# A constant scale for the softmax's exp, and a later place for the low half of x

**Profiler page.** The page is one execution under the profiler, slowest core; times in us unless marked ns, Lnnn a source line. Parts: engine busy times, 40 slices in busy tenths (PEclk is TensorE's granted clock), DMA queues, the critical chain, the costliest instruction groups (busy, mean ns, idle before and its releaser), DMA issues.

```text
span 472.2 us, 7613 instructions
## 1 busy us (share of the span) xinstructions
PE 394.4 (84%) x2916; PEld 157.4 (33%) x2916; DVE 285.9 (61%) x558; ACT 361.3 (77%) x456; POOL 154.7 (33%) x216
## 2 busy tenths in 40 slices
PE   3897377788788888878896988888888989999995
PEld 3564312313123132111231311121113356666654
DVE  3999886545833418993134289939132295857665
ACT  1264079796989988989997799999999856556561
POOL 5559447513521114221120022020100245464562
PEclk9799559989999999999999999999999999999999
DMA  7400001100000000110000012101000000001011
GB/s 218 89 1 1 0 3 45 47 2 0 24 24 24 26 1 0 46 44 24 24 2 24 1 44 69 46 26 43 1 24 1 14 10 1 28 18 44 2 44 46
DMA packets 15563, 13.37 MB, mean 28 GB/s; under 512 B 6048, under 2 KB 12960, under 8 KB 15520
## 3 DMA queue, kind: packets, MB, share of 16 engines
q1 hardware_dynamic: 14272, 12.20, 8.2%
q10 hardware_dynamic: 1248, 0.59, 0.5%
HBM read 6.50 MB, written 2.10 MB: 18 GB/s over the span
## 4 chain that ended last, share of the span: by engine, by line
ACT 40%; PE 36%; DVE 12%; issue 8%; POOL 2%; DMA 1%; POOLq 0%; DVEq 0%; ACTq 0%
ACT probs L527 39%; PE pp L1098 11%; PE pp L1052 9%; PE pp L1035 5%; PE pp L1114 5%; PE pp L999 3%; POOL probs L461 2%; DMA x<-in_L_attn_x_dram 1%; DVE stats L575 1%; PE pp L964 1%; ACT stacks L301 1%; PE pp L1081 1%; DVE probs L796 1%; DVE nva L566 0%; DVE nvb L567 0%
## 5 line engine op out<-in xcount | busy, mean ns | idle before, releaser
L527 ACT ACTIVATE probs<-pp,escale 128x1024 f32<-128x1024 f32 (+3 forms) x320 | 284.0, 1037 | 23.8 <-PE pp L1035 23.7
L1052 PE MATMUL pp<-probs,vst 128*32 128x512 f32 (+3 forms) x1280 | 152.7, 548 | 4.5 <-POOL probs L461 3.5
L1035 PE MATMUL pp<-stacks 64*128 64x512 f16 (+3 forms) x640 | 107.0, 358 | 46.0 <-ACT probs L527 39.9
L461 POOL TENSOR_SCALAR_AFFINE_SELECT probs<-probs 128x256 f32<-128x256 f32 x128 | 62.8, 505 | 248.9 <-ACT probs L527 248.8
L1035 PEld LDWEIGHTS pp<-stacks 64*128 64x128 f16 x640 | 27.9, 93 | 182.6 <-ACT probs L527 153.5
L480 POOL TENSOR_TENSOR probs<-probs 128x512 f32<-128x512 f32 x28 | 42.7, 1524 | 35.7 <-ACT probs L548 35.6
L1098 PE MATMUL pp<-xh,qkv 128*128 128x512 f16 x128 | 48.5, 379 | 1.4 <-DVE probs L889 1.4
L1098 PE MATMUL pp<-xl,qkv 128*128 128x512 f16 x128 | 48.5, 379 | 0.0
L539 ACT ACTIVATE probs<-pp 128x512 f32<-128x512 f32 x32 | 19.1, 597 | 30.2 <-PE pp L1098 30.0
L1052 PEld LDWEIGHTS pp<-probs,vst 128*32 128x32 f32 x1280 | 25.5, 108 | 43.8 <-issue 29.5
L860 DVE COPY yraw<-pp 128x512 f32<-128x512 f32 x16 | 11.0, 690 | 47.8 <-PE pp L1052 47.8
(11 more groups left out here) (147 smaller groups left out, 399.4 us busy)
## 6 DMA issues: line engine op xcount, KB each, us to landing
x<-in_L_attn_x_dram SPq DMA_DIRECT2D x4, 512.0 KB, 9.7
w<-in_L_ffn_w_gate_up_dram SPq DMA_DIRECT2D x8, 256.0 KB, 2.7
ynum<-yraw SPq DMA_DIRECT2D x16, 128.0 KB, 2.7
yden<-yraw SPq DMA_DIRECT2D x16, 128.0 KB, 2.8
out_dram<-x SPq DMA_DIRECT2D x3, 512.0 KB, 3.0
w<-in_L_ffn_w_proj_dram SPq DMA_DIRECT2D x4, 256.0 KB, 2.8
out_dram<-x SPq DMA_DIRECT2D x4, 128.0 KB, 1.8
wqkv<-in_L_attn_Wq_dram ACTq DMA_DIRECT2D x1, 256.0 KB, 9.0
```

The costliest lines, as they stand in the source:

```text
L461: nc.gpsimd.affine_select(out=v, in_=v, compare_op=ALU.is_ge, fill=0.0, base=0, pattern=[[0, 2], [1, BLK]], channel_multiplier=-1).then_in ...
L527: nc.scalar.activation(probs_v[:, n % PRING, 2 * p:2 * p + 2, off:CH], pair(SLOT[("S", n, p)])[:, :, off:CH], ACT.Exp, scale=escale[:, 0:1 ...
L1035: ins = mm(pair(SLOT[u])[:, j, off:CH], kst[rows, i, BLK * s:BLK * (s + 1)], qst[rows, c % 2, RATIO // 2 * i + p, off:CH], start=True, sto ...
L1052: ins = mm(acc(i)[32 * r:32 * r + 32, off:CH], vst[:, s, i, :], probs_v[:, n % PRING, r, off:CH], start=s == 0, stop=n == LASTV[(c, i)])
```

**Starting point.**

- time, median of 3: 475.31 us
- the profiled execution's own time: 474.05 us
- its span: 472.2 us
- busy: PE, ACT, DVE, POOL: 394.4, 361.3, 285.9, 154.7 us
- exps (L527): 320, 284.0 us busy
- chain that ended last: ACT, PE, DVE, issue: 40%, 36%, 12%, 8%
- of it the exps alone: 39%
- first score matmul: at 61.74 us
- the first feed-forward matmuls on the chain: at 374.88 us
- POOL without work after the first chunk: 11.61 us, until 103.27 us
- PE in a step of that stage: for example 0.30 us idle between 208.45 and 210.46 us

**Computes.**

```python
xn = layernorm(x)
q_hat = q / (norm(q) + 1e-6);  k_hat = k / (norm(k) + 1e-6)
q_r = rope(q_hat * alpha[h] * sqrt(16));  k_r = rope(k_hat)
scores = q_r @ k_r.T / sqrt(16)             # causal
attn = softmax(scores);  y = (attn @ v) @ Wo + bo
h = silu(xn @ gate.T) * (xn @ up.T)         # ternary weights, F = 1024
out = x + y + rms_norm(h) @ proj.T
```

**Change tried.** The guard limits alpha to +-131008 and keeps the largest power of two not above max|alpha| (between 0.5 and 65535) in the tile kscale. k is multiplied by kscale in place of 2^14, q by alpha 2^14 / kscale, so the scores carry 2^14 whatever alpha is, and exp's scale is the constant 2^-14; the tile escale, its semaphore and the wait for it go. The exponent's shift by alpha, in the extra rows of qs, now goes with 2^15. POOL no longer makes xl ahead of all masks but after the masks of the first chunk's last step and the copies of v, ahead of adding the bias bo to the first chunk of x.

```diff
-            nc.gpsimd.memset(qs[:, :, HEADS:KSLOT, SPLIT:SPLIT + 3], float(2 ** UNIT))
+            nc.gpsimd.memset(qs[:, :, HEADS:KSLOT, SPLIT:SPLIT + 3], float(2 ** SHIFT))
...
             values(0)
             rope_block(0)
-            for c in range(NCH):
-
-                cols = slice(CH * c, CH * (c + 1))
-                pool.wait_ge(xh_ready, CH // (2 * BLK) * (c + 1))
-                nc.gpsimd.tensor_tensor(xl[:, :, cols], xT[:, :, cols], xh[:, :, cols], ALU.subtract).then_inc(xl_ready, 1)
+            pool.wait_ge(xh_ready, PAIRS)
...
                 if n == BPC * RATIO - 1:
                     for k in range(1, NCH):
                         values(k)
+                    for k in range(NCH):
+                        cols = slice(CH * k, CH * (k + 1))
+                        nc.gpsimd.tensor_tensor(xl[:, :, cols], xT[:, :, cols], xh[:, :, cols],
+                                                ALU.subtract).then_inc(xl_ready, 1)
...
-                    if n == 0:
-                        act.wait_ge(escale_ready, 1)
...
                         nc.scalar.activation(probs_v[:, n % PRING, 2 * p:2 * p + 2, off:CH],
                                              pair(SLOT[("S", n, p)])[:, :, off:CH], ACT.Exp,
-                                             scale=escale[:, 0:1]).then_inc(probs_ready, 1)
+                                             scale=2.0 ** -RAW).then_inc(probs_ready, 1)
...
             def guard():
 
+                link(nc.vector.tensor_scalar(alpha[:, :], alpha[:, :], ALPHA_MAX, -ALPHA_MAX, ALU.min, ALU.max))
...
-                link(nc.vector.tensor_scalar(ainv[:, :], amax[:, :], -1.0, 2.0 ** -60, ALU.mult, ALU.max))
-                link(nc.vector.tensor_single_scalar(escale[:, :].bitcast(i32), ainv[:, :].bitcast(i32), 0x7f800000,
+                link(nc.vector.tensor_scalar(ainv[:, :], amax[:, :], -1.0, 0.5, ALU.mult, ALU.max))
+                link(nc.vector.tensor_scalar(ainv[:, :], ainv[:, :], 65535.0, None, ALU.min))
+                link(nc.vector.tensor_single_scalar(kscale[:, :].bitcast(i32), ainv[:, :].bitcast(i32), 0x7f800000,
                                                     ALU.bitwise_and))
-                link(nc.vector.tensor_scalar(ainv[:, :].bitcast(i32), escale[:, :].bitcast(i32), -1.0,
-                                             float((254 + UNIT) << 23), ALU.mult, ALU.add))
-                nc.vector.tensor_scalar(escale[:, :], escale[:, :], 2.0 ** (-2 * UNIT), None,
-                                        ALU.mult).then_inc(escale_ready, 1)
-                nc.vector.memset(asc[:, HEADS:QKH], float(2 ** UNIT))
+                link(nc.vector.tensor_scalar(ainv[:, :].bitcast(i32), kscale[:, :].bitcast(i32), -1.0,
+                                             float((254 + RAW) << 23), ALU.mult, ALU.add))
+                nc.vector.tensor_copy(asc[:, HEADS:QKH], kscale[:, 0:1].broadcast_to([128, GROUPS]))
                 nc.vector.tensor_scalar(asc[:, 0:HEADS], alpha[:, :], ainv[:, 0:1], None, ALU.mult)
-                link(nc.vector.tensor_scalar(ash[:, :], ash[:, :], ainv[:, 0:1], None, ALU.mult))
+                link(nc.vector.tensor_scalar(ash[:, :], ash[:, :], 2.0 ** (RAW - SHIFT), None, ALU.mult))
```

More of the change, by code:

```diff
@@ L22 @@
 KSLOT = HEADS + 2 * GROUPS
-UNIT = 14
+RAW = 14
+SHIFT = 15
+ALPHA_MAX = 131008.0
 LAG = 2
@@ L116, in layer_kernel @@
         asc = sb("asc", [128, QKH], f32)
-        escale = sb("escale", [128, 1], f32)
+        kscale = sb("kscale", [128, 1], f32)
         ainv = sb("ainv", [128, 1], f32)
@@ L240, in layer_kernel @@
         big_ready = sem("big_ready")
-        escale_ready = sem("escale_ready")
         gate_psum, up_psum = sem("gate_psum"), sem("up_psum")
@@ L764, in row_maxima @@
                             dve.wait_ge(rm_done, g * (RATIO * BPC) + i * BPC + (base + tb + 2))
-                            then(nc.vector.tensor_scalar(parts[:, 0:1], m[:, 0:1], 2.0 ** -UNIT, None, ALU.mult))
-                            then(nc.vector.scalar_tensor_tensor(out=m[:, 1:2], in0=m[:, 0:1], scalar=2.0 ** -UNIT,
+                            then(nc.vector.tensor_scalar(parts[:, 0:1], m[:, 0:1], 2.0 ** -SHIFT, None, ALU.mult))
+                            then(nc.vector.scalar_tensor_tensor(out=m[:, 1:2], in0=m[:, 0:1], scalar=2.0 ** -SHIFT,
                                                                 in1=parts[:, 0:1], op0=ALU.mult, op1=ALU.subtract))
```

**Forecast.** The prediction took the start, up to the first scores at 61.7 us, and the attention to about 374 us, paced by ScalarE's exps, as what matters. Sum: 475.3 - 6.5 - 20 = about 448 us, range 440 to 457.

**After the run.** The kernel now needs 5.8% less time.

The changed kernel takes 447.47 us (median of four runs, 446.64 to 449.45) against 475.53 us for the kernel before on the same chip: a ratio of 0.9419, 95% interval 0.9383 to 0.9454. The profiled execution took 446.64 us, its span is 444.8 us.

The account below looks back on a forecast made before the run.

Parts of the forecast that it names:

- The exps' price: Attention: reading scale from a tile costs each exp 0.07 to 0.10 us of pace, 22 to 32 us over 320 exps.
- Three quarters of it on the path: Attention: some steps are PE's or POOL's, so three quarters of ScalarE's saving shortens the kernel, 20 us.
- The start: Before the first scores: four DVE operations on qs stop crawling beside POOL's xl, 6.8 us less 0.3 for the guard: 6.5 us.
- The 1.8 us expected of them: Before the first scores: the four DVE operations on qs should need about 1.8 us with POOL quiet, instead of 8.6.
- xl behind the first chunk's masks: POOL after the first chunk's masks: xl's 9.15 us fit its pause, x plus bias needed some 15 us later; counted nothing.
- The room: POOL behind the first chunk's masks: it idles 11.6 us before the next mask, where xl's 9.15 us land.
- The way to the other side: Exp's length not the scale's, and xl with bias sum overruns POOL's 11.6 us pause, stalling DVE: about 477 us; slower 0.03.

**Why the prediction was right in its sum, and which of its steps were off.**

The kernel came out at 447.47 us where 448 was forecast; the terms of the forecast's sum, 475.3 - 6.5 - 20, give 448.8. The main cause is exp's scale: back to back, an exp that reads its scale from a 128x1 tile takes its turn every 0.997 us, one with a constant scale every 0.905 us. With the scale alone put back into a tile the kernel took 468.23 us, 20.8 us more. The second cause is xl: with xl alone put back ahead of the masks it took 455.03 us, 7.6 us more.

- **The exps' price, forecast as 0.07 to 0.10 us of pace each, in all 22 to 32 us on ScalarE.** The size held: 0.092 us in the middle of a pass by the exps' starts, 0.088 by PE's steps, and 27.0 us less busy time over the 320 exps (284.0 to 257.0). That the time goes into reading an operand from a tile is shown from the other side: with a constant scale but the bias read from a tile of zeros, the kernel took 467.33 us at the old pace of 1.99 us per step of two exps. The working behind the size was off in two places that offset each other, which is luck. It put about 0.15 us of an exp's length down to the scale, because a 128x512 exp outlasts copies and squares of that size; measured on exps that start behind a wait, the scale's reading is 0.09 us (1.11 to 1.02 us for 128x1024). And it took something off because part would be hidden back to back; nothing was, the pace fell by the same 0.09 us. The Trainium skill, "ScalarE: Activation LUTs", section "What ACT_TABLE_LOAD costs", gives about 93 ns for each 128x1 pointer operand; the trace agrees with 88 to 92 ns of pace.
- **Three quarters of it on the path, 20 us.** The attention stage fell by 19.75 us, 0.73 of the 27.0. The rest did not vanish but became waiting: ScalarE's idle time ahead of its exps rose from 23.8 to 30.7 us, nearly all of it released by PE's score matmuls, while PE's idle time ahead of those fell from 46.0 to 27.9 us. In the middle of a pass all of the gain arrives: PE's gap between the two pairs of score matmuls of a step closed from 0.30 to 0.12 us (271.10 to 271.22 us), so PE still waits for exps there. Elsewhere less of it arrives. Counted from the first exp of one chunk to that of the next, the second chunk gained 3.1 us (61.60 to 58.46) where ACT's busy time fell by 5.2; the last one, up to the first feed-forward matmul, gained 9.0 us (123.88 to 114.92) where it fell by 10.9. In the second chunk PE sets the start: from 87.46 us, where the chain turns from exps to matmuls, to 101.33 us the chain holds nothing but PE, and between 88 and 91 us the granted clock was 0.50, the lower of its two levels, 1.2 GHz.
- **The start, forecast as 6.8 us for four small DVE operations on qs that crawl beside POOL's xl, less 0.3 us for the two operations more that DVE needs for alpha's power of two: 6.5 us.** The mechanism was right, and the sizes were off. The four operations fell from 8.61 to 1.25 us, 7.36 us, as they take 0.21 to 0.42 us each without POOL beside them. The 1.8 us expected of them leaned on a copy of 0.51 us at 81.16 us in the kernel before, said to run with POOL quiet; but POOL was at its masks then, from 79.46 to 82.63 us. DVE reaches the first of the four at 44.07 in place of 43.92 us, 0.15 us later and not 0.3. Another 0.46 us was not in the sum: from the start of PE's sixteen turns (transposes) of k to the first score took 3.91 us in place of 4.37, as the turns took 1.42 us in place of 1.89. The granted clock around them was 0.59 (50 to 54 us) in place of 0.50 (57 to 61.7 us). Together 7.36 - 0.15 + 0.46 = 7.67 us. The clock's part is not the change's alone, as it differs between executions: in the kernel with the bias in a tile, which is the same up to here for PE, the clock was 1.00, the higher level of 2.4 GHz, and the turns took 1.07 us. PE's gap ahead of the turns does not settle it: 6.2 us before, 2.4 after, 3.4 in that kernel. What raised the clock there is open.
- **xl behind the first chunk's masks, counted as nothing.** That held for the time: with xl put back ahead of the masks the attention stage took 293.8 us, with xl behind them 293.4. The room was less than forecast. POOL was through with xl and the sum of x and the bias 2.73 us ahead of the next mask. That sum was done at 91.08 us and used at 101.44 us, 10 us later and not 15. It also held DVE once, as it now falls beside the normalising of y: that took 1.55 us where it took 0.69, in a place where DVE then had 9.81 us to spare.
- **The way to the other side, 477 us, by exps that do not get shorter and a pause of POOL that is overrun.** Neither came: the exps' length did depend on the operand, and POOL's pause held.

The stall of DVE is shown to go by POOL's instructions: with xl ahead of the masks, but in sixteen pieces, the four operations took 2.80 us, about one piece of 0.76 us each, against 8.61 us, one piece of 2.29 us each, with four pieces. That kernel took 451.04 us.

**What to carry to other kernels.**

Where a run of activations sets the pace, look at what each reads besides its tile: a scale that is the same for all can be moved into a factor that is multiplied in elsewhere, and here that was worth about 0.09 us on each of 320 exps. Judge the gain by what stands behind it: 73% of it arrived, all of it in the middle of a pass, where PE had 0.30 us of a step to spare and needed to give 0.18, and less where PE holds the path. Work for a neighbouring engine that nothing waits for yet can still hold the path up through the instructions it makes wait; put it where that engine's neighbour is off the path, or, failing that, cut it into small instructions.

**What the runs showed of the hardware.**

- A 128x1 bias of zeros read from a tile costs an exp as much as a scale does: 760 ns for 128x512 against 758 with the scale and 696 with neither, and 1.99 us per step against 1.81. In back-to-back runs the recorded length of an exp is a poor measure of it: after the change the lengths grow from 1.07 to 1.27 us along one pass (295.65 to 310.12 us) at an unchanged pace. The exps that start behind a wait (1.11 against 1.02 us) and the pace agree on 0.09 us, where the mean length fell by less (1158 to 1091 ns).
- While POOL works on a tensor operation with two inputs in SBUF, DVE's f16 copies within SBUF and its operations with two SBUF inputs wait for the POOL instruction then at work. A reduction with one input (1.49 us) did not, nor did f16 copies out of PSUM (two took 1.29 us beside xl in sixteen pieces, and 1.29 us with POOL quiet) and the reciprocal (3.34 us beside xl and without). The Trainium skill, "GPSIMD Engine Reference", section "Specifications", names as contenders those DVE instructions that run in a two-port mode or have two SBUF inputs; the trace agrees with the two-input ones (1.97 us against 1.48 for the squaring) and with the reduction. That the unit of waiting is one POOL instruction is what the pieces of 2.29 and 0.76 us show here, and it goes both ways: the POOL piece beside that squaring took 1.91 us where most others took 0.66.
- The granted clock over the same PE turns was 0.59 and 1.00 in two kernels that give PE the same work up to there, and the turns took 1.42 and 1.07 us: some tenths of a microsecond of the start are not the change's alone.
